# A DLRM tower on one core: nine one-hot tables instead of ten, look-ups 512 samples wide, and table loads that wait for one another

## The chip, the cores and the metric

The kernel runs on one core of a Trainium2 chip. The metric is the time on the device in microseconds (us), lower is better. A core has TensorE (PE: matrix products), VectorE (DVE), ScalarE (ACT), GpSimd (POOL) and SyncE (SP), which run side by side, each in the order of its own program, and wait for one another by semaphores; 16 DMA engines move data.

## The reference

For each of 2048 samples, 26 rows of 128 numbers are fetched from 26 tables by index (tables of 1000, 1250, 12500 or 125000 rows). With the 128 dense features they give all pairwise dot products; these and the dense features go through three layers (607 to 512 to 256 to 1). `sparse_values` holds the fetched rows, one for each sample and field.

```python
sd = jnp.einsum('bfd,bd->bf', sparse_values, dense_features)
ss = jnp.einsum('bfd,bgd->bfg', sparse_values, sparse_values)
iu, ju = jnp.triu_indices(F, k=1)
pairs = ss[:, iu, ju]
return jnp.concatenate([dense_features, sd, pairs], axis=1)
...
z = z.reshape(z.shape[0], -1)
h = jnp.concatenate([z, r_dense_features], axis=1)
h = jnp.maximum(h @ W_top1 + b_top1, 0.0)
h = jnp.maximum(h @ W_top2 + b_top2, 0.0)
y = h @ W_top3
```

All numbers are float32.

## The kernel before

The samples are cut into 16 tiles of 128, two tiles to a pair. The rows of the 26 fields reach the embedding buffer `embed` (one column a field, both tiles of a pair) in two ways.

Ten small tables (`ONE_HOT`, eight of 1000 rows, two of 1250) are looked up on TensorE. Each is loaded whole as 125 partitions of 8 or 10 rows (a chunk is one row of each partition), cast by ScalarE to its high part (`split_high`, L491) and split by VectorE into a low part (`split_low`, L678). For each chunk VectorE makes a one-hot tile by comparing the samples' indices, broadcast to all partitions by a SyncE DMA (`load_ids`, L263), with the chunk's row numbers (`one_hots`, L696). TensorE multiplies the high and the low part with it into `found` (`look_up`, L341 and L343): this is a step. A set of look-ups has 84 steps. The first set covers the first two pairs with 512 columns a step; each later set covers one pair with 256. One-hot tiles lie in a ring of 8 places of 256 columns. ScalarE copies each finished look-up to `fixed` (`keep_lookups`, L500 and L505) and later places all ten fields into `embed` (`place_fixed`, L526 and L531).

The other 16 fields are gathered row by row: GpSimd issues 256 indirect DMAs, one for each tile and field (L322), in groups of four fields, at most ten groups ahead. TensorE turns a group by transposes (`turn`, L356), and ScalarE (groups 0 and 2) or VectorE (groups 1 and 3) copies it to `embed` (`keep_turned`, L518, L519, L712).

Then TensorE multiplies each sample's fields with themselves in halves of a tile (`gram_half`, L369). ScalarE and VectorE select the products into `slots` and move them to `zpairs` (`copy_slots` L544, `lay_over` L720, `move_slots` L550 and L735), and the three layers follow (L389, L404, L414, L430).

The order of each engine is written out by hand. After the first set come seven units, one a pair, for u = 0 to 6. Unit u turns tiles a = 2u and b = 2u + 1, makes their Gram products, and runs the layers of pair u - 1. Between these parts stand the look-up steps of pair u + 2: the table `GAPS` says how many steps follow each part. Unit 6 has none, and the last two half pairs are finished behind it. At a unit's end each engine does the Gram product of b's second half, 12 steps, the third layer and 8 steps; the next unit then begins with `turn_a0`.

The table loads are issued at the start: tables 1, 3, 5, 7 by ScalarE, the others by SyncE between the loads of the indices. The tenth waits for a staging buffer to come free.

Of the kernel before, what the change touches and what calls it, by code (L numbers as in the profile page):

```python
# [9 lines left out]
F32 = mybir.dt.float32  # L10
# [9 lines left out]
NT, NP = B // TILE, B // PAIR  # L20


ONE_HOT = (2, 12, 17, 18, 19, 20, 24, 25, 0, 4)
CHUNKS = (8,) * 8 + (10,) * 2
# [5 lines left out]
RING = 8  # L30
N_STAGED = 9
N_ROWS = 10
# [19 lines left out]

FIRST_STEPS = 2 * STEPS
# [7 lines left out]
def steps_by(u, name):  # L61

    names = list(GAPS)
    return FIRST_STEPS + STEPS * min(u, NP - 2) + (
        sum(GAPS[n] for n in names[:names.index(name) + 1]) if u < NP - 2 else 0)


def step_place(step):

    width = 2 if step < FIRST_STEPS else 1  # L70
    u = 0 if width == 2 else 2 + (step - FIRST_STEPS) // STEPS
    at = (step if width == 2 else (step - FIRST_STEPS) % STEPS) // width
    k = max(k for k in range(NO) if FIRST[k] <= at)
    return u, k, at - FIRST[k], k if u == 0 else NO * (u - 1) + k


def table_end(q):

    if q < NO:
        return 2 * FIRST[q + 1]  # L80
    return FIRST_STEPS + STEPS * (q // NO - 1) + FIRST[q % NO + 1]

# [51 lines left out]
def build(nc, gather_ids, one_hot_ids, x_t, tables, w1_pairs, w_top1, b1_cols, w_top2, b2_cols, w3_cols,  # L134
          row_numbers, over_mask, identity, out):
    with ExitStack() as ctx:
# [7 lines left out]
        gathered = sb("gathered", [128, N_ROWS, 4, D], F32)  # L144
        fixed = sb("fixed", [128, NO, 2, PAIR], F32)
# [3 lines left out]
        ids_row = sb("ids_row", [128, N_IDS, 2, PAIR], I32)  # L149
        onehot = sb("onehot", [OH_K, RING, PAIR], F32R)  # L150
# [26 lines left out]
        found = [ctx.enter_context(nc.psum_tensor(f"found{i}", [128, 2, PAIR], F32)) for i in range(2)]  # L177
# [17 lines left out]
        rows_landed = [sem(f"rows_landed{i}") for i in range(N_ROWS)]  # L195
# [44 lines left out]
        def buffer_of(k):  # L240
            return k if k < N_STAGED else 4

        def load_table(engine, k):
            if k >= N_STAGED:
                engine.wait_ge(low_ready, buffer_of(k) + 1)
            engine.dma_start(table[buffer_of(k)][:, 0:CHUNKS[k], :],
# [4 lines left out]
        def _(sp):  # L251
            def load_ids(r):

                if r >= N_IDS:

                    before = r - N_IDS
                    sp.wait_ge(onehot_ready, table_end(before if before < NO else 2 * before - NO + 1))
                if r < NO:
                    ids = one_hot_ids[:, r, 0:2 * PAIR].rearrange("o (u n) -> o u n", u=2)
                else:  # L260
                    u, k = 2 + (r - NO) // (NO // 2), (r - NO) % (NO // 2)
                    ids = one_hot_ids[:, 2 * k:2 * k + 2, PAIR * u:PAIR * (u + 1)]
                sp.dma_start(ids_row[:, r % N_IDS], ids.to_broadcast([128, 2, PAIR])  # L263
                             ).then_inc(ids_loaded[r % N_IDS], 16)
# [5 lines left out]
            load_ids(0)  # L270
            load_table(sp, 0)
            load_ids(1)
            load_table(sp, 2)
            load_ids(2)
            load_table(sp, 4)
            load_ids(3)
            load_table(sp, 6)
            sp.dma_start(ident[:], identity).then_inc(consts_loaded, 16)
            sp.dma_start(mask[:], over_mask).then_inc(consts_loaded, 16)
            load_ids(4)  # L280
            load_table(sp, 8)
            load_ids(5)
# [590 lines left out]
```

## Time and profile before

| | us |
|---|---|
| median of 3 runs (432.8 to 440.32) | 437.02 |
| the profiled execution | 435.94 |
| its span, first to last instruction | 434.1 |
| busy: PE / DVE / ACT / POOL | 358.2 / 262.9 / 169.0 / 253.6 |

The profile comes from one execution. An engine's busy time counts its operations; register, branch, semaphore and DMA-issuing instructions are not in it, except for GpSimd's indirect DMAs. Matrix products are pipelined, so that one's duration is longer than the distance to the next one; the distance between the starts of two alike is what a step costs. An idle time is put down to what ended it. A letter q behind an engine's name means its queue, which issues DMAs. Clock 1.00 is TensorE's full speed, 2.4 GHz, and 0.50 is 1.2 GHz.

### The profile page before, as it was taken

Reading aid. Unit: us, or ns where it says so; the run is one execution under the profiler, and the core shown is the slowest. Engines: PE = TensorE matmul, PEld = TensorE weight load, DVE = VectorE, ACT = ScalarE, POOL = GpSimd, SP = SyncE. Lnnn points to the kernel's source line nnn. Section 1 sums busy time; section 2 is a strip of 40 time slices with the busy share of each in tenths; the row PEclk is TensorE's granted clock in tenths of the full one; section 3 lists DMA queues with packets and bytes.
Section 4 is the critical chain, followed back from the end, with each engine's and each line's share of the span. In section 5 each row is a group of like instructions: output and inputs, shape, how many; then the busy total and the mean of one; then the engine's idle time right before and its main releaser. Section 6 shows DMA issues by size and latency. Waiting matters only on the chain.

```text
span 434.1 us, 14111 instructions
## 1 busy us (share of the span) xinstructions
PE 358.2 (83%) x6104; PEld 320.2 (74%) x6104; DVE 262.9 (61%) x767; ACT 169.0 (39%) x357; POOL 253.6 (58%) x269
## 2 busy tenths in 40 slices
PE   0039877969989998999959998999899989849766
PEld 0036665759879988898959997898799877637656
DVE  0049987958896759575963869676947452221430
ACT  1023431514461537143811546154614382472331
POOL 0178877774777777737772677657773777710000
PEclk9999998979999999899989999999989989967998
DMA  3545762473342244314241424334430212200000
GB/s 104 169 158 183 205 233 77 83 241 68 89 103 79 74 80 91 89 41 92 76 79 49 74 71 100 81 60 78 98 82 26 57 52 56 57 14 3 2 2 2
DMA packets 23730, 36.65 MB, mean 84 GB/s; under 512 B 7827, under 2 KB 16147, under 8 KB 23669
## 3 DMA queue, kind: packets, MB, share of 16 engines
q1 hardware_dynamic: 14828, 16.29, 16.8%
q0 software_dynamic: 8192, 16.79, 13.9%
q10 hardware_dynamic: 650, 2.69, 1.6%
q8 instruction: 48, 0.79, 0.7%
q14 instruction: 12, 0.10, 0.1%
HBM read 35.74 MB, written 0.01 MB: 82 GB/s over the span
## 4 chain that ended last, share of the span: by engine, by line
PE 71%; DVE 10%; issue 6%; DMA 5%; ACT 5%; SPq 3%; ACTq 0%; DVEq 0%
PE found L341 17%; PE found L343 15%; PE gram L369 13%; PE acc L404 11%; PE acc L414 7%; DVE onehot L696 6%; PE turned L356 4%; PE acc L389 4%; DMA table<-in_tbl 3%; SPq L267 2%; DMA ids_row<-in_one_hot_ids 2%; DVE embed L712 2%; ACT zpairs L550 1%; DVE zpairs L735 1%; DVE low L678 1%
## 5 line engine op out<-in xcount | busy, mean ns | idle before, releaser
L322 POOL DMA_INDIRECT gathered<-in_tbl,index_all x256 | 252.5, 986 | 126.8 <-issue 74.4
L341 PE MATMUL found<-onehot,high 125*128 125x256 f32 (+1 forms) x588 | 175.9, 327 | 44.5 <-DVE onehot L696 41.5
L696 DVE TENSOR_SCALAR onehot<-ids_row,row_no 125x256 fp32r<-125x256 int32 (+1 forms) x588 | 190.7, 391 | 4.4 <-PE found L343 3.3
L343 PE MATMUL found<-onehot,low 125*128 125x256 f32 (+1 forms) x588 | 164.4, 308 | 0.8 <-issue 0.8
L341 PEld LDWEIGHTS found<-onehot,high 125*128 125x128 f32 x588 | 116.6, 198 | 54.0 <-DVE low L678 28.2
L343 PEld LDWEIGHTS found<-onehot,low 125*128 125x128 f32 x588 | 117.0, 199 | 5.1 <-issue 1.0
L369 PE MATMUL gram<-embed 128*32 128x27 f32 x4096 | 56.9, 198 | 15.7 <-issue 8.4
L369 PEld LDWEIGHTS gram<-embed 128*32 128x32 f32 x4096 | 47.8, 112 | 26.7 <-issue 21.6
L404 PE MATMUL acc<-zpairs,w1p 128*128 128x256 f32 (+1 forms) x216 | 51.9, 381 | 0.0
L404 PEld LDWEIGHTS acc<-zpairs,w1p 128*128 128x128 f32 x216 | 41.8, 210 | 5.6
L720 DVE COPY_PREDICATED slots<-mask,gram 128x192 f32<-128x192 int32 x32 | 11.9, 373 | 53.2 <-ACT slots L544 50.7
L356 PE MATMUL turned<-ident,gathered 128*128 128x128 f32 x256 | 38.6, 278 | 5.8 <-ACT embed L519 5.8
L544 ACT COPY slots<-gram 128x192 f32<-128x192 f32 x32 | 10.2, 319 | 81.9 <-PE gram L369 81.9
L531 ACT COPY embed<-fixed 128x1280 f32<-128x1280 f32 (+2 forms) x17 | 40.5, 2385 | 0.0
L743 DVE TENSOR_SCALAR h<-acc,b 128x256 f32<-128x256 f32 (+1 forms) x18 | 8.2, 454 | 49.2 <-PE acc L404 49.2
L505 ACT COPY fixed<-found 128x256 f32<-128x256 f32 x60 | 22.4, 374 | 38.3 <-PE found L343 37.8
L356 PEld LDWEIGHTS turned<-ident,gathered 128*128 128x128 f32 x256 | 30.2, 143 | 7.8 <-issue 6.4
L550 ACT COPY zpairs<-slots 32x192 f32<-32x192 f32 (+1 forms) x100 | 33.6, 336 | 1.2
L414 PE MATMUL acc<-h,w 128*128 128x256 f32 (+1 forms) x144 | 30.2, 358 | 2.2 <-DVE h L743 1.2
L712 DVE COPY embed<-turned 128x512 f32<-128x512 f32 x32 | 22.0, 686 | 16.4 <-PE turned L356 16.1
L414 PEld LDWEIGHTS acc<-h,w 128*128 128x128 f32 x144 | 24.3, 190 | 5.3 <-issue 2.8
L389 PE MATMUL acc<-dense_t,w1d 128*128 128x256 f32 (+1 forms) x72 | 22.9, 402 | 3.3 <-ACT dense_t L577 2.3
(26 smaller groups left out, 130.2 us busy)
## 6 DMA issues: line engine op xcount, KB each, us to landing
ids_row<-in_one_hot_ids SPq DMA_DIRECT2D x40, 256.0 KB
gathered<-in_tbl,index_all POOLq DMA_INDIRECT x256
table<-in_tbl ACTq DMA_DIRECT2D x4, 500.0 KB
table<-in_tbl SPq DMA_DIRECT2D x4, 500.0 KB
w1p<-in_w_pairs SPq DMA_DIRECT2D x1, 768.0 KB
dense_t<-in_x_t SPq DMA_DIRECT2D x1, 768.0 KB
table<-in_tbl SPq DMA_DIRECT2D x1, 625.0 KB
table<-in_tbl ACTq DMA_DIRECT2D x1, 625.0 KB
```

Source lines behind the costliest of these rows:

```text
L322: nc.gpsimd.indirect_dma_start(gathered[:, group % N_ROWS, n, :], None, tables[GATHERED[g]], bass.IndirectOffsetOnAxis(ap=index_all[:, gro ...
L341: nc.tensor.matmul(found[q % 2][:, 0:width, :], high[k][:, c, :], columns_of_step, start=(c == 0), stop=False)
L343: nc.tensor.matmul(found[q % 2][:, 0:width, :], low[k][:, c, :], columns_of_step, start=False, stop=(c == CHUNKS[k] - 1)).then_inc(onehot_ ...
L356: mm = nc.tensor.transpose(turned[group % 2][:, n, :], gathered[:, group % N_ROWS, n, :], ident[:])
L369: mm = nc.tensor.matmul(gram[b][QUAD * j:QUAD * (j + 1), NC * i:NC * (i + 1)], sample, sample[:, 0:NC], start=True, stop=True)
L389: nc.tensor.matmul(acc[c % 2][:, 0:wide], w1d[:, 128 * c:128 * (c + 1)], dense, start=True, stop=False)
L404: mm = nc.tensor.matmul(acc[c % 2][:, 0:wide], w1p[:, s, 128 * c:128 * (c + 1)], z, start=False, stop=(s == KCH - 1))
L414: mm = nc.tensor.matmul(acc[o][:, 0:PAIR if half_of(v) is None else TILE], w2[:, c, 128 * o:128 * (o + 1)], h1[:, c, columns(v)], start=(c ...
L531: ins = nc.scalar.copy(embed[tile % 2][:, :, NG + first:NG + end], fixed[:, first:end, tile // 2 % 2, at:at + TILE].rearrange("p f n -> p ...
L550: ins = nc.scalar.copy(zpairs[pair_of(v) % 2][QUAD * q:QUAD * (q + 1), :, 64 * j + i.start:64 * j + i.stop], slots[QUAD * j:QUAD * (j + 1) ...
L696: nc.vector.tensor_scalar(onehot[:, step % RING:step % RING + width, :], ids, row_no[0:OH_K, row:row + 1], None, ALU.is_equal).then_inc(on ...
L712: nc.vector.tensor_copy(embed[tile % 2][:, :, 4 * g:4 * (g + 1)], turned[group % 2][:].rearrange("p f n -> p n f")).then_inc(turned_kept[g ...
```

## The change

One table less is looked up by one-hot tiles: field 4 is gathered, so that there are nine one-hot tables with 74 steps a set, and 17 gathered fields. Every set is now 512 columns wide and covers two pairs; there are four sets. The ring has 6 places of 512 columns. The steps of a set are spread over two units: 40 in an even unit (u = 0, 2, 4), 34 in an odd one, and an odd unit has none behind `turn_b3`. The gathered fields are turned in five groups of 4, 4, 3, 3, 3, and GpSimd gathers at most two tiles ahead. All table loads are issued by SyncE, each followed by its table's indices; from the third on a load waits until the one two before it has landed. All one-hot tiles are made by VectorE, as before. The placing of the fixed fields for the last tile moves from the end of unit 6 to a later point of ScalarE's program. `fixed` has room for three pairs; in the set that covers pairs 2 and 3 a look-up is copied in two halves.

```diff
-ONE_HOT = (2, 12, 17, 18, 19, 20, 24, 25, 0, 4)
-CHUNKS = (8,) * 8 + (10,) * 2
+ONE_HOT = (2, 12, 17, 18, 19, 20, 24, 25, 0)
+CHUNKS = (8,) * 8 + (10,)
...
-RING = 8
+RING = 6
...
+GROUPS = (4, 4, 3, 3, 3)
...
-GAPS = {"turn_a0": 2, "turn_a1": 4, "turn_a2": 2, "turn_a3": 10, "gram_a0": 8, "layer_1a": 4, "gram_a1": 6,
-        "layer_1b": 4, "turn_b0": 2, "turn_b1": 4, "turn_b2": 2, "turn_b3": 8, "gram_b0": 4, "layer_2": 4,
-        "gram_b1": 12, "layer_3": 8}
+GAPS = {"turn_a0": (1, 1), "turn_a1": (1, 1), "turn_a2": (1, 1), "turn_a3": (1, 1), "turn_a4": (4, 5),
+        "gram_a0": (4, 5), "layer_1a": (2, 2), "gram_a1": (3, 5), "layer_1b": (2, 2),
+        "turn_b0": (1, 2), "turn_b1": (1, 2), "turn_b2": (1, 3), "turn_b3": (1, 4), "turn_b4": (4, 0),
+        "gram_b0": (2, 0), "layer_2": (2, 0), "gram_b1": (5, 0), "layer_3": (4, 0)}
...
+            for k in range(NO):
+                if k >= 2:
+
+                    sp.wait_ge(table_loaded[k - 2], 16)
+                load_table(sp, k)
+                load_ids(k)
...
-                    nc.tensor.matmul(found[q % 2][:, 0:width, :], high[k][:, c, :], columns_of_step,
+                    nc.tensor.matmul(found[q % 2][:], high[k][:, c, :], onehot[:, step % RING, :],
                                      start=(c == 0), stop=False)
...
-            for k in (1, 3, 5, 7):
-                load_table(act, k)
...
                 keep_lookups_at(u, "turn_a3")
+                if u > 0:
+                    keep_turned(a, 4)
+                keep_lookups_at(u, "turn_a4")
                 copy_slots(a, 0)
...
                 copy_slots(b, 1)
-                place_fixed(b + 2)
+                if u < NP - 2:
+                    place_fixed(b + 2)
...
             copy_slots(NT - 2, 1)
             hidden(v, 2)
+            place_fixed(NT - 1)
```

The first place is the start on SyncE. Before, the loads of indices and tables follow one another freely, and four tables are on ScalarE's queue beside them:

```order
L266 DMA index_all<-in_gather_ids 128x16x16
L267 DMA row_no<-in_row_numbers 128x8
L268 DMA counting<-in_row_numbers 128x10
L263 DMA ids_row<-in_one_hot_ids 128x512
L246 DMA table<-in_tbl 125x1024
L263 DMA ids_row<-in_one_hot_ids 128x512
L246 DMA table<-in_tbl 125x1024
```

Now, in the same place:

```order
L261 DMA index_all<-in_gather_ids 128x16x17
L262 DMA row_no<-in_row_numbers 128x8
L263 DMA counting<-in_row_numbers 128x10
L247 DMA table<-in_tbl 125x1024
L257 DMA ids_row<-in_one_hot_ids 128x512
L247 DMA table<-in_tbl 125x1024
L257 DMA ids_row<-in_one_hot_ids 128x512
L247 DMA table<-in_tbl 125x1024 [waits table_loaded0]
L257 DMA ids_row<-in_one_hot_ids 128x512
L247 DMA table<-in_tbl 125x1024 [waits table_loaded1]
L257 DMA ids_row<-in_one_hot_ids 128x512 [waits onehot_ready]
```

Table 0 stands one place earlier, the tables that ScalarE issued stand in this queue, and each load has a wait ahead of it.

The second place is ScalarE at the border of two units, from the copy of the last Gram products of unit 1 (an odd unit) to the kept groups of unit 2. Before:

```order
L544 COPY slots<-gram 128x12x16
L526 COPY embed<-dense_t 128x128x2
L531 COPY embed<-fixed 128x128x10
L505 COPY fixed<-found 128x256
L574 COPY dense_t<-acc 1x2x32 x4
L505 COPY fixed<-found 128x256
L518 COPY embed<-turned 128x128x4
L519 COPY embed<-turned 128x128x4
L550 COPY zpairs<-slots 32x3x64 x4
L519 COPY embed<-turned 128x128x4
```

Now:

```order
L539 COPY slots<-gram 128x12x16
L521 COPY embed<-dense_t 128x128x2
L526 COPY embed<-fixed 128x128x9
L569 COPY dense_t<-acc 1x2x32 x4
L512 COPY embed<-turned 128x128x4
L513 COPY embed<-turned 128x128x4
L545 COPY zpairs<-slots 32x3x64 x4
L513 COPY embed<-turned 128x128x3
L545 COPY zpairs<-slots 32x3x64 x8
L513 COPY embed<-turned 128x128x3
```

The kept look-ups (L505) are gone from this border, since no look-up step stands there, and a fifth kept group comes behind the moved slots.

## Rows read from the trace of the kernel before

**Rows 1.** The page, part 1: busy us (share of the span) xinstructions

```profile
PE 358.2 (83%) x6104; PEld 320.2 (74%) x6104; DVE 262.9 (61%) x767; ACT 169.0 (39%) x357; POOL 253.6 (58%) x269
```

**Rows 2.** Stages: length, busy PE PEld DVE ACT POOL, PEclk, DMA share, GB/s

```profile
28.20:83.30 55.10, 46.82 (x187) 36.46 (x188) 48.86 (x99) 17.20 (x23) 43.52 (x39) 0.97 0.55 161
304.80:350.90 46.10, 44.02 (x778) 40.77 (x777) 31.76 (x102) 19.65 (x43) 30.50 (x33) 0.96 0.27 65
```

**Rows 3.** Start and end of the first set in time: start us, us, engine

```profile
0.75 2.07 ACTq L246 DMA_DIRECT2D table<-in_tbl  x4
...
1.24 9.92 SPq L267 DMA_DIRECT2D row_no<-in_row_numbers  x1
...
13.64 1.33 SPq L246 DMA_DIRECT2D table<-in_tbl  x1
...
25.32 1.99 ACT L491 CAST high<-table 125x1024 fp32r<-125x1024 f32 x2 [21.19 <-DMA table<-in_tbl]
31.08 1.05 ACT L491 CAST high<-table 125x1024 fp32r<-125x1024 f32 x1 [3.77 <-DMA table<-in_tbl]
...
28.24 0.76 PE L341 MATMUL found<-onehot,high 125*128 125x512 f32 x1 [28.24 <-DVE onehot L696]
...
83.06 0.28 PE L341 MATMUL found<-onehot,high 125*128 125x256 f32 x1
```

**Rows 4.** DMA issues: size, median us from issue to landing

```profile
index_all<-in_gather_ids SPq DMA_DIRECT2D x1, 128.0 KB, 19.5
ident<-in_identity SPq DMA_DIRECT2D x1, 64.0 KB, 2.7
```

**Rows 5.** A stretch before any look-up, columns as in rows 2

```profile
4.00:6.00 2.00, 0.00 (x0) 0.00 (x0) 0.00 (x0) 0.13 (x1) 0.00 (x0) 1.00 0.36 126
```

**Rows 6.** TensorE's look-up steps of both widths in time

```profile
44.19 0.39 PE L341 MATMUL found<-onehot,high 125*128 125x512 f32 x1
...
44.64 0.39 PE L341 MATMUL found<-onehot,high 125*128 125x512 f32 x1
...
231.53 0.28 PE L341 MATMUL found<-onehot,high 125*128 125x256 f32 x1
...
231.77 0.28 PE L341 MATMUL found<-onehot,high 125*128 125x256 f32 x1
```

**Rows 7.** Waits of TensorE in units 1 to 5: us, times, longest

```profile
PE found L341 <- DVE onehot L696: 6.4, 4, 1.6
...
PE found L341 <- ACT fixed L505: 1.6, 1, 1.6
```

**Rows 8.** ScalarE at the border of units 5 and 6, in time

```profile
346.33 2.55 ACT L531 COPY embed<-fixed 128x1280 f32<-128x1280 f32 x1
...
349.04 0.84 ACT L574 COPY dense_t<-acc 1x64 f32<-1x64 f32 x4
...
351.97 0.59 ACT L519 COPY embed<-turned 128x512 f32<-128x512 f32 x1
352.45 1.43 ACT L550 COPY zpairs<-slots 32x192 f32<-32x192 f32 x4
...
354.50 2.87 ACT L550 COPY zpairs<-slots 32x192 f32<-32x192 f32 x8
```

**Rows 9.** TensorE in unit 6 and behind it, in time

```profile
350.79 1.04 PE L356 MATMUL turned<-ident,gathered 128*128 128x128 f32 x8
...
354.83 2.11 PE L369 MATMUL gram<-embed 128*32 128x27 f32 x128 [1.05 <-DVE embed L712]
...
383.53 1.73 PE L356 MATMUL turned<-ident,gathered 128*128 128x128 f32 x7 [4.00 <-ACT embed L519]
```

**Rows 10.** The chain that ended last: the last group turned

```profile
407.32 0.45 PE turned L356 x4
```

**Rows 11.** Gathers from 35 to 52.9 us, and from 300 to 345 us

```profile
L322 POOL DMA_INDIRECT gathered<-in_tbl,index_all x12 | 14.4, 1202 | 3.7 <-issue 3.7
...
L322 POOL DMA_INDIRECT gathered<-in_tbl,index_all x31 | 29.5, 952 | 15.3 <-issue 8.8 <-PE turned L356 6.5
```

More of the change, by code:

```diff
@@ L49, with gap, table_end @@
 OH_CHUNKS = 8
-FIRST_STEPS = 2 * STEPS
-GAPS = {"turn_a0": 2, "turn_a1": 4, "turn_a2": 2, "turn_a3": 10, "gram_a0": 8, "layer_1a": 4, "gram_a1": 6,
-        "layer_1b": 4, "turn_b0": 2, "turn_b1": 4, "turn_b2": 2, "turn_b3": 8, "gram_b0": 4, "layer_2": 4,
-        "gram_b1": 12, "layer_3": 8}
+GROUPS = (4, 4, 3, 3, 3)
+GROUP_AT = tuple(sum(GROUPS[:g]) for g in range(len(GROUPS)))
+N_GROUPS = len(GROUPS)
+GAPS = {"turn_a0": (1, 1), "turn_a1": (1, 1), "turn_a2": (1, 1), "turn_a3": (1, 1), "turn_a4": (4, 5),
[3 rows of a table added]
 def steps_by(u, name):
+    if u >= NP - 2:
+        return STEPS * NB
     names = list(GAPS)
-    return FIRST_STEPS + STEPS * min(u, NP - 2) + (
-        sum(GAPS[n] for n in names[:names.index(name) + 1]) if u < NP - 2 else 0)
+    done = sum(GAPS[n][u % 2] for n in names[:names.index(name) + 1])
+    return STEPS * (u // 2 + 1) + done + (sum(gap[0] for gap in GAPS.values()) if u % 2 else 0)
+def gap(u, name):
+    return GAPS[name][u % 2] if u < NP - 2 else 0
+def table_end(q):
+    return STEPS * (q // NO) + FIRST[q % NO + 1]
 def step_place(step):
-    width = 2 if step < FIRST_STEPS else 1
-    u = 0 if width == 2 else 2 + (step - FIRST_STEPS) // STEPS
-    at = (step if width == 2 else (step - FIRST_STEPS) % STEPS) // width
+    at = step % STEPS
     k = max(k for k in range(NO) if FIRST[k] <= at)
[L74 to L81, printed above, removed]
+    return k, at - FIRST[k], NO * (step // STEPS) + k
 CHUNK_AT = {OH_CHUNKS: 0, 10: OH_CHUNKS}
@@ L194, in build @@
         lookup_kept = sem("lookup_kept")
-        rows_landed = [sem(f"rows_landed{i}") for i in range(N_ROWS)]
+        rows_landed = [sem(f"rows_landed{i}") for i in range(2 * N_GROUPS)]
         turned_ready = [sem(f"turned_ready{i}") for i in range(2)]
@@ L296, in _ @@
             sp.dma_start(w3[:], w3_cols).then_inc(weights_loaded, 16)
-            for r in range(NO + N_IDS, NO + (NO // 2) * (NP - 2)):
-                load_ids(r)
+            for q in range(NO + N_IDS, NO * NB):
+                load_ids(q)
             sp.wait_ge(act_out, 4 * N_UNITS)
@@ L329, in look_up @@
             def look_up(first, end):
-                width = 2 if first < FIRST_STEPS else 1
-                for step in range(first, end, width):
-                    u, k, c, q = step_place(step)
+                for step in range(first, end):
+                    k, c, q = step_place(step)
                     if c == 0:
@@ L420, in second_layer @@
                         turn(turning, c)
+                if turning is not None:
+                    turn(turning, 4)
             def third_layer(v):
@@ L441, in _ @@
                 a, b = 2 * u, 2 * u + 1
-                for g in range(4):
+                for g in range(N_GROUPS):
                     if u > 0:
@@ L455, in _ @@
                 look_up_at(u, "layer_1b")
-                for g in range(4):
+                for g in range(N_GROUPS):
                     turn(b, g)
@@ L469, in _ @@
             v = NP - 2
-            for g in range(4):
+            for g in range(N_GROUPS):
                 turn(NT - 2, g)
```

220 lines of the change are left out of this document (101 added, 119 removed).

## The prediction

> **What bounds the kernel now.** I read the page first, then the run cut into its stages, then the start, single look-up steps and unit borders in order of time, and last the gathers.
>
> TensorE is busy 358.2 of 434.1 us [rows 1], so what moves the time is what TensorE does and where it waits. The run falls into four parts. Nothing is multiplied before 28.2: the first table lands at 25.3 and is cast there, and the first look-up starts at 28.24 [rows 3]. The first set then lasts until the 256-column steps begin at 83.06 [rows 3]; in it VectorE is busy 48.86 of 55.1 us [rows 2], making one-hot tiles and low parts. Then come unit 0 and the units 1 to 5, about 46 us each, with TensorE busy 44.02 of 46.1 at a mean clock of 0.96 [rows 2]; in units 1 to 5 it waits 6.4 us for one-hots and 1.6 for a kept look-up [rows 7]. Unit 6 starts with its transposes at 350.79 and has no look-ups [rows 9]; the last group is turned at 407.3, 26.8 us before the end [rows 10].
>
> **Why the start takes 25 us.** ScalarE issues four table loads at 0.75, and SyncE's second DMA, a small one, sits 9.92 us in issue, so that table 0 leaves at 13.64 and lands at 25.32 [rows 3]. The index list takes 19.5 us to land, where the 64 KB identity takes 2.7 [rows 4]. From 4 to 6 us the 16 DMA engines are busy a share of 0.36 and move 126 GB/s [rows 5]. I read this as five of the 16 engines full (5/16 is 0.31) with table rows at 24 to 25 GB/s each, while the others have done their part of the index list; the small DMAs wait for those five. Tables come in on them at one per 5.8 us: table 0 at 25.32, the next awaited one, with id rows and gathers in between, at 31.08 [rows 3].
>
> **The change, step by step.** The sum is made against the profiled execution: 434.1 us of span and 1.84 us around it (435.94), 1.1 below the median of the runs.
>
> *Start.* No table is queued beside the index list any more. It should drain within 4 us, and table 0 then leaves at about 5. Landing: 2.7 as for the identity, and 4.1 for 512,000 bytes at 126 GB/s, less overlap: 11.5, an estimate. That is 13.8 us earlier. If the small DMAs block SyncE by themselves, table 0 leaves about a microsecond before the 13.64 of now and lands at 19, only 6.3 earlier; I take 11.5, since by 4 us the share has fallen to that of five engines.
>
> *First set.* Two tables are in flight, so the five engines stay full: seven more tables at 5.8, and the ninth, a quarter longer, 6.9: it lands at 59.0. From landing to first look-up took 2.9 (25.32 to 28.24); a cast and a split of 1,280 columns add 0.4, ten steps at 0.455 (44.19 to 44.64 [rows 6]) are 4.6, and 0.7 stands for a slower clock: 67.6 instead of 83.06. So start and first set give 15.5, of which 13.8 is the start. VectorE alone, with nine tenths of its 48.86 [rows 2], would end the set at 11.5 + 2.9 + 44 = 58; TensorE at half speed, as in its first matmul (0.76 against 0.39 [rows 3, 6]), would end the last table 4.6 later, 72.
>
> On the pacing, the trace shows 2.7 us for a transfer that moves little [rows 4]; with two tables in flight that part lies under the other table and costs nothing. Were it to show in each of the seven loads that wait, the sum would be 19 us more, 437 instead of 418. The Trainium skill, "DMA: Bandwidth & Descriptors", section "Rules for kernel authors", says to issue a DMA early and wait for it late, so that its fixed cost is overlapped, which speaks against a wait ahead of a load; by that rule the second number is the one to fear.
>
> *Look-ups.* A 512-column step takes 0.455, a 256-column step 0.24 (231.53 to 231.77) [rows 6]; two of the latter do the work of one of the former, so width alone gives 5%, and the tenth table's removal 12%. Unit 0 goes from 84 x 0.24 = 20.2 to 40 x 0.455 = 18.2, with 0.3 back for a fifth group: -1.7. Units 1 to 5 go from 420 x 0.24 = 100.8 to 182 x 0.455 = 82.8 (34 steps in odd units, 40 in even ones): -18.0. One more transpose in each of ten tiles and a fifth hand-over cost about 0.2 each: +2.0. VectorE makes 182 tiles for 420, of twice the width, and the ring reaches 6 x 0.455 = 2.7 us ahead instead of 8 x 0.24 = 1.9; the waits of 6.4 and 1.6 [rows 7] go: -8.0.
>
> *What the shorter units uncover.* At a unit's end ScalarE places the fixed fields for the next tile (2.55, and some 0.4 for the dense columns), copies the output of the third layer (0.84), keeps group 0 (0.59 for each of two copies), moves slots (1.43), keeps group 2, moves slots (2.87) [rows 8] and now also keeps group 4, for which the Gram product waits: with nine fields, 10.4 us from the end of the last Gram product. Before, 20 look-up steps, 4.8 us, stand behind that product and 18 steps between the transposes, and group 4 does not exist. After it, an odd unit has no step left there and the next even unit 8: TensorE has 0.35 + 1.95 + 3.6 = 5.9 us of work and waits 4.6, in units 2 and 4. Odd units keep 9 steps of cover at the border and wait about 1.5, and 0.8 more before the second tile's product, which has no step ahead of it: 2.3. Sum: 2 x 4.6 + 3 x 2.3 = +16.1. So units 1 to 5 give -18.0 + 2.0 - 8.0 + 16.1 = -7.9.
>
> Unit 6 follows an odd unit without cover: from its first transpose to its first Gram product took 4.0 (350.79 to 354.83) and will take 9.9: +5.9; the fifth group costs 0.3 once more. On the other side the placing for tile 15 moves out of the way of the wait of 4.00 us at 383.53 [rows 9]; beside the fifth group's chain some 1.5 of that is left as a gain, an estimate. Sum +4.7.
>
> For the clock I add 2.0: TensorE idles some 3 us at each even border, and the stages with idle stretches have means of 0.96 and 0.97 against full speed, 2.4 GHz [rows 2].
>
> *Gathers.* 272 instead of 256, each 0.952 busy and 0.30 to the next: 1.25 [rows 11]. They may be two tiles ahead. Tile 3 must wait for the transposes of tile 1, some 20 us into unit 0, at 87.6; thirteen tiles of 17 at 1.25 end at 364, and TensorE wants the last group at 389. They cost nothing while TensorE is no faster than that.
>
> Sum: -13.8 - 1.7 - 1.7 - 7.9 + 4.7 + 2.0 = -18.4; span 415.7, time 417.5, say **418**, 4% below the median.
>
> **The rivals.**
>
> *The border costs nothing.* If ScalarE is already through its chain when TensorE comes (it is busy 19.65 of 46.1 us [rows 2]), the 16.1 and 6.2 fall out: 395. Then the gathers set the end as well: 364 + 2.7 to land + 26.8 from the last group + 1.84 = 395. For it: before, ScalarE was the cause of one wait of 1.6 us only. Against it: the chain is a plain sum of rows on one in-order engine. With half of it: 406.
>
> *The loads starve the first set.* Each paced load shows its 2.7 us: 7 x 2.7 = 19 more, 437; with half of them, 428. For it: every load now hangs on another's landing, and id rows wait for one-hot tiles in the same queue. Against it: two tables are in flight. If table 0 lands at 19 alone: 425.
>
> *Gathers become slow, and the kernel slower.* Under 512-column one-hot tiles a gather took 1.202 + 0.30 = 1.50 (35 to 52.9 us), against 1.25 beside 256-column ones [rows 11]. At 1.50 the thirteen tiles end at 87.6 + 221 x 1.50 = 419, and the time is 419 + 2.7 + 26.8 + 1.84 = 450. It decides from a pitch of about 1.35, at which the last group lands when TensorE wants it. Against it: the 1.50 stands where VectorE is nearly always busy, 48.86 of 55.1 [rows 2], with table splits in between; in the units it was busy 31.76 of 46.1 and gets less to do. The Trainium skill, "SBUF — State Buffer", section "Who interferes with whom", states that a VectorE instruction in a 2-port mode and GpSimd exclude each other for the whole instruction; by that a longer one-hot tile holds a gather longer, and the longer gathers of the first set agree (1.202 against 0.952).
>
> **How the numbers follow.** Forecast, 410 to 428: 0.60. Border cheap, 395 to 409: 0.20. Loads starve, 426 to 438: 0.13. Gathers slow, 440 to 453: 0.05. Rest, from clock and fetch stalls, near 440: 0.02. A measurement of this kernel tells about 2% from no change, so faster is below 428.3 and slower above 445.8. Faster: nearly all of the first, all of the second, a fifth of the third: 0.81. Slower: most of the fourth: 0.05. Same: 0.14. The range from 399 to 434 leaves out the lowest third of the second case, the top third of the third, the fourth and the rest, about 0.18.
>
> **What the new profile would show.** Right: the index list lands before 6 us, table 0 near 11.5; casts about 5.8 apart; the first 74 steps end near 68; TensorE waits for ScalarE's kept groups at the even borders, about 3 us for group 0 and 1 for group 4; hardly a wait for one-hots after the first set; gathers end near 365. Wrong: SyncE stuck on its second DMA without any table queued; casts 7 us or more apart; borders without waits; GpSimd never waiting for TensorE and gathers above 1.35 apart.

## The result, and the profile after

The changed kernel takes 417.75 us (median of 4, 416.67 to 418.39), the kernel before 435.86 beside it (432.8 to 440.32): a ratio of 0.9605, interval 0.9541 to 0.9668. The forecast was 418. The total came out, and its parts did not: the start and the first set gave 6.8 us less than forecast and unit 6 cost 3.4 more, while unit 0 and units 1 to 5 gave 6.4 and 3.9 more and the rest and the clock together came out 1.2 better. That they cancel so nearly is luck.

The page of the kernel after, busy time by engine, answers to [rows 1]:

```profile
PE 336.1 (81%) x5536; PEld 271.4 (65%) x5536; DVE 203.4 (49%) x474; ACT 164.8 (40%) x347; POOL 285.1 (69%) x285
```

Now the stages after: first set, unit 0, units 1 to 5, unit 6, the rest (columns as in [rows 2]):

```profile
15.90:74.40 58.50, 42.89 (x162) 32.83 (x163) 41.31 (x87) 15.96 (x21) 47.22 (x38) 0.94 0.64 190
74.40:103.60 29.20, 27.43 (x613) 21.90 (x612) 21.15 (x52) 14.97 (x25) 18.63 (x18) 1.00 0.41 106
103.60:322.20 218.60, 200.73 (x3415) 161.18 (x3413) 117.34 (x272) 91.99 (x196) 168.01 (x167) 0.98 0.30 76
322.20:359.40 37.20, 25.50 (x616) 20.70 (x610) 7.74 (x19) 16.50 (x35) 28.06 (x31) 0.86 0.21 54
359.40:414.40 55.00, 39.58 (x739) 34.76 (x738) 13.90 (x43) 23.02 (x68) 12.97 (x14) 0.86 0.08 20
```

And the same four stages behind the first set in the kernel before:

```profile
83.10:120.40 37.30, 32.41 (x698) 30.35 (x697) 29.44 (x95) 15.40 (x24) 25.15 (x26) 0.91 0.45 126
120.40:350.80 230.40, 216.85 (x3883) 200.22 (x3882) 161.51 (x513) 98.22 (x215) 154.98 (x164) 0.98 0.34 75
350.80:378.40 27.60, 23.35 (x610) 19.49 (x608) 7.33 (x17) 12.81 (x27) 20.52 (x23) 0.94 0.20 54
378.40:434.10 55.70, 38.93 (x743) 33.86 (x736) 14.10 (x43) 22.16 (x66) 2.32 (x3) 0.84 0.02 6
```

Set beside the forecast, in us:

| stage | before | after | gain | forecast |
|---|---|---|---|---|
| start and first set, end | 83.1 | 74.4 | -8.7 | -15.5 |
| unit 0 | 37.3 | 29.2 | -8.1 | -1.7 |
| units 1 to 5 | 230.4 | 218.6 | -11.8 | -7.9 |
| unit 6 | 27.6 | 37.2 | +9.6 | +6.2 |
| the rest | 55.7 | 55.0 | -0.7 | -1.5 |
| clock, inside the stages | | | | +2.0 |
| sum | | | -19.7 | -18.4 |

The start after, in time: SyncE's small DMA, table 0, GpSimd's first gather, and ScalarE's casts of the tables 0, 5, 6, 7 and 8.

```profile
1.24 1.30 SPq L262 DMA_DIRECT2D row_no<-in_row_numbers  x1
...
3.06 0.38 SPq L247 DMA_DIRECT2D table<-in_tbl  x1
```

```profile
4.29 1.09 POOL L314 DMA_INDIRECT gathered<-in_tbl,index_all  x1 [2.27 <-DMA index_all<-in_gather_ids]
```

```profile
12.99 1.04 ACT L483 CAST high<-table 125x1024 fp32r<-125x1024 f32 x1 [10.96 <-DMA table<-in_tbl]
...
42.77 1.05 ACT L483 CAST high<-table 125x1024 fp32r<-125x1024 f32 x1 [4.02 <-DMA table<-in_tbl]
48.78 1.05 ACT L483 CAST high<-table 125x1024 fp32r<-125x1024 f32 x1 [4.48 <-DMA table<-in_tbl]
57.97 1.04 ACT L483 CAST high<-table 125x1024 fp32r<-125x1024 f32 x1 [7.65 <-DMA table<-in_tbl]
66.43 1.26 ACT L483 CAST high<-table 125x1280 fp32r<-125x1280 f32 x1 [5.97 <-DMA table<-in_tbl]
```

The small DMA takes 1.30 in issue instead of 9.92 [rows 3], and the index list has landed at 4.3 instead of some 20 [rows 4]. Casts come 6 us apart up to table 6, and then 9.2 and 8.5.

TensorE's waits after, in units 1 to 5 (answers to [rows 7]) and then in unit 6:

```profile
PE gram L359 <- issue: 7.2, 6, 2.2
PE turned L345 <- ACT embed L513: 5.2, 2, 2.6
PE gram L359 <- ACT embed L513: 3.3, 3, 1.2
PE found L331 <- DVE onehot L693: 0.5, 1, 0.5
```

```profile
PE turned L345 <- ACT embed L513: 6.0, 4, 3.8
PE gram L359 <- issue: 4.5, 2, 2.6
PE gram L359 <- ACT embed L513: 0.9, 1, 0.9
```

One-hots are hardly waited for any more (0.5). TensorE waits for ScalarE's kept groups at the borders instead. The "issue" ahead of Gram products, which the view puts down to no engine, is of two kinds. Unit 2 shows both: a copy of ScalarE, and TensorE's Gram product behind it:

```profile
153.11 0.60 ACT L513 COPY embed<-turned 128x384 f32<-128x384 f32 x1
```

```profile
153.81 1.74 PE L359 MATMUL gram<-embed 128*32 128x27 f32 x118 [1.14 <-issue]
157.75 0.36 PE L359 MATMUL gram<-embed 128*32 128x27 f32 x10 [2.21 <-issue]
```

The product starts 0.10 us behind the end of that copy, which is the fifth kept group, so its 1.14 is a wait for ScalarE after all. Four of the six idle times in units 1 to 5, 3.1 us together, are like that, each 0.10 behind such a copy, and so is the 2.59 in unit 6 (the lines below: 331.67 + 0.59, and 332.36). The 2.21 stands inside a product, behind 118 of its 128, where no engine is waited for. Such stalls are 4.1 us of the 7.2 in units 1 to 5 and 1.9 of the 4.5 in unit 6.

ScalarE at the border of units 5 and 6 shows the chain (answers to [rows 8]), and below it TensorE's transposes and its first Gram product there:

```profile
322.96 2.14 ACT L526 COPY embed<-fixed 128x1152 f32<-128x1152 f32 x1
325.00 0.84 ACT L569 COPY dense_t<-acc 1x64 f32<-1x64 f32 x4
325.87 0.58 ACT L512 COPY embed<-turned 128x512 f32<-128x512 f32 x1
...
328.78 2.87 ACT L545 COPY zpairs<-slots 32x192 f32<-32x192 f32 x8
331.67 0.59 ACT L513 COPY embed<-turned 128x384 f32<-128x384 f32 x1
```

```profile
322.23 1.09 PE L345 MATMUL turned<-ident,gathered 128*128 128x128 f32 x8
327.09 0.85 PE L345 MATMUL turned<-ident,gathered 128*128 128x128 f32 x6 [3.77 <-ACT embed L513]
...
332.36 2.18 PE L359 MATMUL gram<-embed 128*32 128x27 f32 x128 [2.59 <-issue]
```

Last, GpSimd's gathers: beside the first set, in units 1 to 5, and the last one.

```profile
L314 POOL DMA_INDIRECT gathered<-in_tbl,index_all x38 | 50.0, 1315 | 11.6 <-issue 11.6
```

```profile
L314 POOL DMA_INDIRECT gathered<-in_tbl,index_all x167 | 169.7, 1016 | 50.9 <-issue 50.0 <-PE turned L345 0.9
```

```profile
375.38 0.94 POOL L314 DMA_INDIRECT gathered<-in_tbl,index_all  x1 [0.30 <-issue]
```

### The profile page after: what moved, and what is told of

Same layout as the page of the kernel before. It is cut to its first block, busy times and chain, and to the rows that moved or that the text cites. A ratio compares the mean times of both kernels' runs of the same rounds, so it can differ in the third digit from the quotient of the medians.

```text
span 414.4 us, 12570 instructions
## 1 busy us (share of the span) xinstructions
PE 336.1 (81%) x5536; PEld 271.4 (65%) x5536; DVE 203.4 (49%) x474; ACT 164.8 (40%) x347; POOL 285.1 (69%) x285
## 4 chain that ended last, share of the span: by engine, by line
PE 68%; DMA 15%; ACT 8%; issue 7%; DVE 1%; SPq 1%; ACTq 0%
DMA table<-in_tbl 15%; PE found L331 14%; PE gram L359 13%; PE found L333 13%; PE acc L394 11%; PE acc L404 6%; PE turned L345 6%; PE acc L379 4%; ACT embed L513 2%; ACT zpairs L545 1%; ACT embed L526 1%; ACT dense_t L569 1%; ACT embed L512 1%; PE acc L422 0%; ACT slots L539 0%
## 5 line engine op out<-in xcount | busy, mean ns | idle before, releaser
L314 POOL DMA_INDIRECT gathered<-in_tbl,index_all x272 | 284.1, 1044 | 90.2 <-issue 80.8
L331 PE MATMUL found<-onehot,high 125*128 125x512 f32 x296 | 130.7, 442 | 28.2 <-DVE onehot L693 28.2
L693 DVE TENSOR_SCALAR onehot<-ids_row,row_no 125x512 fp32r<-125x512 int32 x296 | 131.5, 495 | 14.7 <-PE found L333 13.7
L333 PE MATMUL found<-onehot,low 125*128 125x512 f32 x296 | 120.6, 407 | 0.0
L331 PEld LDWEIGHTS found<-onehot,high 125*128 125x128 f32 x296 | 58.6, 198 | 40.7 <-DVE low L681 15.9
L333 PEld LDWEIGHTS found<-onehot,low 125*128 125x128 f32 x296 | 58.8, 198 | 10.4 <-issue 0.7
L394 PE MATMUL acc<-zpairs,w1p 128*128 128x256 f32 (+1 forms) x216 | 52.9, 388 | 0.0
L526 ACT COPY embed<-fixed 128x1152 f32<-128x1152 f32 (+2 forms) x17 | 36.4, 2142 | 0.0
L513 ACT COPY embed<-turned 128x384 f32<-128x384 f32 (+1 forms) x48 | 26.8, 559 | 16.1 <-PE turned L345 14.7
L483 ACT CAST high<-table 125x1024 fp32r<-125x1024 f32 (+1 forms) x9 | 9.6, 1070 | 52.0 <-DMA table<-in_tbl 52.0
L707 DVE COPY embed<-turned 128x512 f32<-128x512 f32 (+1 forms) x32 | 20.5, 642 | 16.7 <-PE turned L345 16.5
## 6 DMA issues: line engine op xcount, KB each, us to landing
dense_t<-in_x_t SPq DMA_DIRECT2D x1, 256.0 KB, 18.4
```

What stands on the lines that cost most here:

```text
L314: nc.gpsimd.indirect_dma_start(gathered[:, tile % 2, r, :], None, tables[GATHERED[r]], bass.IndirectOffsetOnAxis(ap=index_all[:, tile, r:r ...
L331: nc.tensor.matmul(found[q % 2][:], high[k][:, c, :], onehot[:, step % RING, :], start=(c == 0), stop=False)
L333: nc.tensor.matmul(found[q % 2][:], low[k][:, c, :], onehot[:, step % RING, :], start=False, stop=(c == CHUNKS[k] - 1)).then_inc(onehot_us ...
L394: mm = nc.tensor.matmul(acc[c % 2][:, 0:wide], w1p[:, s, 128 * c:128 * (c + 1)], z, start=False, stop=(s == KCH - 1))
L513: nc.scalar.copy(embed[tile % 2][:, :, GROUP_AT[g]:GROUP_AT[g] + GROUPS[g]], turned[group % 2][:, 0:GROUPS[g]].rearrange("p f n -> p n f") ...
L526: ins = nc.scalar.copy(embed[tile % 2][:, :, NG + first:NG + end], fixed[:, first:end, tile // 2 % 3, at:at + TILE].rearrange("p f n -> p ...
```

## The experiments

Ratios are to the kernel before, run on the same chip beside each. The changed kernel itself, run again, gave another first set and another ratio; that is the yardstick, so it stands first.

**The changed kernel again.** No edit.

> The changed kernel unaltered, beside the others of this set of runs on the same chip. Expected 415 to 419; it says how far its first set (74.4), with the eighth and ninth casts at 58.0 and 66.4, differs from one execution to the next: 1 us or less if the DMA engines take their loads in the same order each time, 2 to 4 us (78.0 was seen with the same code in this stretch) if not.

414.87 (412.57 to 416.55), ratio 0.9491, interval 0.9411 to 0.9572. Its first set ended at 77.3 instead of 74.4, with the last casts at 58.9 and 67.7, and its span was still 414.1. So the end of the first set wanders by 3 us, and with two medians of 417.75 and 414.87, a difference under some 3 us to either is not told apart here.

**The start alone, in the kernel before.**

```diff
-            for k in (1, 3, 5, 7):
-                load_table(act, k)
...
+            for k in range(NO):
+                if k >= 2:
+                    sp.wait_ge(table_loaded[k - 2], 16)
+                load_table(sp, k)
+                load_ids(k)
```

> The kernel before (ten tables, 256-column look-ups in the units) with the start of the changed kernel alone: all ten table loads on SyncE, each followed by its index rows, from the third on behind the landing of the one two before. Both theories: index list landed near 4, table 0 cast near 13 instead of 25.3. Theory A, the first look-up's delay is a pure loss (so the prediction had it): the first set keeps its 55 us and ends near 71 instead of 83.1, time about 424 (-12). Theory B, the first set is bound by its table loads once they are paced: casts 6 us apart as in the changed kernel, ten tables end at 13 + 8 x 6 + 8 + 9 + 8 = about 84 to 86, so the start alone gives nothing, 434 to 438, and the changed kernel's gain in this stretch is the table that it leaves out.

430.92 against 433.97, ratio 0.9949, interval 0.9914 to 0.9983: 2.2 us, between 0.7 and 3.7. Table 0 was cast at 12.6 and the look-ups began at 15.5, as hoped, and the first set ended at 80.5 instead of 83.06 [rows 3]. Theory A asked for -12; theory B's nothing is nearly what came.

**The start undone, in the changed kernel.**

```diff
-                if k >= 2:
-                    sp.wait_ge(table_loaded[k - 2], 16)
-                load_table(sp, k)
+                if k % 2 == 0:
+                    load_table(sp, k)
                 load_ids(k)
...
+            for k in (1, 3, 5, 7):
+                load_table(act, k)
             split_high(0)
```

> The changed kernel with its start as before: tables 1, 3, 5, 7 on ScalarE's queue at once, 0, 2, 4, 6, 8 on SyncE between the index rows, no pacing. Both theories: index list landed at 19 to 21, first cast near 25. Theory A (the delay is a pure loss): the first set ends 12 us later than the 74.4 of the changed kernel, time about 430. Theory B (the paced loads bind the set): the tables are there sooner one after another, nine tables at 5.5 us (55.1 us for ten before) from 28.2 end near 78, +3.5, time about 421.

421.51 (415.87 to 422.77), ratio 0.9688, interval 0.9546 to 0.983. TensorE's first look-up, the transposes right behind the first set, and the first and the last cast:

```profile
28.21 0.76 PE L329 MATMUL found<-onehot,high 125*128 125x512 f32 x1 [28.21 <-DVE onehot L693]
```

```profile
72.58 0.49 PE L343 MATMUL turned<-ident,gathered 128*128 128x128 f32 x3
```

```profile
25.29 1.99 ACT L481 CAST high<-table 125x1024 fp32r<-125x1024 f32 x2 [21.35 <-DMA table<-in_tbl]
...
59.35 1.27 ACT L481 CAST high<-table 125x1280 fp32r<-125x1280 f32 x1 [4.70 <-DMA table<-in_tbl]
```

The look-ups start 12 us later and the set ends earlier, at 72.6: nine tables in 44.4 us, 4.9 each, with VectorE busy 41.1. The last table lands 7 us before the changed kernel's. This is theory B, beyond its own number. The median is 3.8 and 6.6 above the two of the changed kernel, but the interval holds the changed kernel's ratio of 0.9605, so a loss is not clear of noise. In the trace, what is lost is lost later, on rows that come late:

```profile
PE turned L343 <- DMA gathered<-in_tbl,index_all: 13.8, 8, 3.2
```

**Gathers late, loads as changed.** This asks whether the late index list alone does that.

```diff
             pool.wait_ge(index_loaded, 16)
+            pool.wait_ge(table_loaded[1], 16)
```

> The changed kernel, but GpSimd's first gather waits until the second table has landed (19 us instead of 4.3); the loads are as they were. Theory, the early index list pays through the gathers: 12 fewer are done when unit 0 begins, GpSimd hardly waits for TensorE any more, TensorE waits for rows some 10 to 14 us in many places (13.8 with the whole start undone), time 419 to 423. Rival, what the whole undone start cost (421.5) came from the order of the table loads, and the gathers catch up, since GpSimd waits 7 to 14 us for TensorE now: 414 to 418.

416.01, ratio 0.9566, interval 0.9485 to 0.9646: no loss. The first gather started at 17.4, GpSimd waited 0.6 us for TensorE instead of 7.2, and rows were not among TensorE's long waits. The tables came earlier, too: the last cast stood at 62.9 instead of 66.4, and the first set ended at 71.3. So the gathers that an early index list lets start slow the table loads beside them. The rival holds: 13 us later is just what the gathers can bear. With the start undone they begin later still, near 21; that these few microseconds alone make its 13.8 was not tried.

**No pacing.** The wait ahead of each table load is taken out.

```diff
-                if k >= 2:
-                    sp.wait_ge(table_loaded[k - 2], 16)
```

> The changed kernel without the waits ahead of the table loads; they stay on SyncE, behind the index list, with the index rows between them. Index list at 4 as before in both theories. Theory, pacing keeps the first set short by landing table 0 early: without it tables 0 to 2 share the engines, table 0 lands at about 20, and the set ends at 15 + 13 + 44 = 72 or later, no gain, 416 to 420. Rival, pacing starves it (two loads in flight, casts 6 apart where VectorE and TensorE need 4.9 a table with the tables there): without it the set is bound by VectorE from about 20 on and ends near 66, 8 us earlier; GpSimd, which waits for TensorE only 7 us, then gives most of it back at rows that are not there: 412 to 415.

413.29, ratio 0.9469, interval 0.94 to 0.9538: as the changed kernel beside it (414.87), with casts at 13.3, 18.9, 24.9, ..., 59.7 and 67.2. Neither theory came true. Tables 2 and 3 were issued at 5.2 and 8.9 instead of 12.8 and 19.1 beside it, and from there on, where the index rows in the same queue wait for one-hot tiles, the tables were issued some 5 us earlier each. They still came 6 us apart. The pacing does nothing for or against.

**Weights later**, and then **nothing but tables**: two steps on why tables 7 and 8 are late.

```diff
-            sp.dma_start(w1d[:], w_top1[0:D, :]).then_inc(weights_loaded, 16)
...
             sp.wait_ge(low_ready, NO)
...
+            sp.dma_start(w1d[:], w_top1[0:D, :]).then_inc(weights_loaded, 16)
```

> The changed kernel with w1d, b1 and w1p (about 1 MB) loaded behind the first set instead of behind the last table load. Theory: these loads made tables 7 and 8 land 9.2 and 8.5 us after the one before instead of 6.0 and 6.9; without them the casts come at 55 and 62, the first set ends 4.8 us earlier, and units keep their length: about 413. Rival: the loads only move, unit 0 becomes longer by what the set gains (its gathers and dense columns wait for them), or VectorE holds the set: 416 to 418.

412.31, ratio 0.9535, interval 0.9468 to 0.9602. That is near the 413 of the theory, but not by its mechanism: the casts stayed at 58.3 and 66.5 and the set ended at 76.1. The theory that the weights delay the tables fell. In the second run the first dense columns went behind table 3 as well:

> As the run with the weights later, and the first 512 columns of the dense features are loaded behind the fourth table instead of behind the ninth, so that nothing but index rows and gathers is left beside tables 7 and 8. Moving the weights alone left the casts at 58.3 and 66.5. Theory, the dense columns delay the tables beside them: casts 7 and 8 near 55 and 62, and the casts behind 20 us later by up to 3; the set ends 2 to 4 earlier. Rival, the last loads are late by themselves (fewer index rows behind them to wait for, all nine in one queue): casts again near 58 and 66.

414.06, ratio 0.9477, interval 0.9407 to 0.9547. The casts of tables 7 and 8 (that of table 6 stood at 49.81):

```profile
57.29 1.05 ACT L483 CAST high<-table 125x1024 fp32r<-125x1024 f32 x1 [5.95 <-DMA table<-in_tbl]
64.49 1.26 ACT L483 CAST high<-table 125x1280 fp32r<-125x1280 f32 x1 [4.70 <-DMA table<-in_tbl]
```

They come 1.6 and 3.2 us earlier than in the changed kernel beside it, and 0.7 and 1.9 earlier than in its first execution. So the dense columns are probably a part of it; why table 7 still takes 7.5 where the others take 6 stays open. The time did not move.

**The bulk loads back in unit 0.**

```diff
             sp.wait_ge(low_ready, NO)
+            sp.wait_ge(onehot_ready, STEPS + RING + 4)
```

> The changed kernel with the bulk loads that stand behind the first set (w1d_last, 768 KB of dense columns, w2, w3) held back until ten one-hot tiles later, some 4 us into unit 0, where the kernel before has them (DMA share 1.02 to 1.06 from 89 to 93, an issue stall of TensorE of 3.7 us, then half clock to 99). Theory, the bulk made that stall and so 6 of the 8.2 us by which unit 0 became shorter: unit 0 grows from 29.2 to 33 to 36, time 421 to 424. Rival, the stall has to do with the number of TensorE's instructions (84 narrow steps in unit 0 before, 40 wide ones now) or with where its program is fetched: unit 0 stays within 1.5 us of 29.2, 417 to 419.

421.19, ratio 0.9634, interval 0.954 to 0.9727, 6.3 above the changed kernel beside it. Unit 0 runs from 80.0 to 113.0, 33.0 instead of 28.7; that it starts 2.7 later is the first set, which wanders by as much without this edit. Stretches of unit 0 (columns as in [rows 2]), and TensorE's Gram product there:

```profile
88.00:90.00 2.00, 0.61 (x24) 0.28 (x23) 0.00 (x0) 0.00 (x0) 0.00 (x0) 1.00 1.00 303
90.00:92.00 2.00, 1.06 (x107) 1.02 (x106) 1.10 (x3) 0.00 (x0) 0.00 (x0) 1.00 0.95 261
92.00:94.00 2.00, 2.00 (x9) 1.58 (x6) 1.60 (x6) 0.45 (x2) 0.00 (x0) 0.56 0.09 32
```

```profile
90.94 1.10 PE L360 MATMUL gram<-embed 128*32 128x27 f32 x106 [2.33 <-issue]
```

With the DMA engines full (share 0.95 to 1.00), TensorE stops in the middle of a Gram product after 22 of 128 products, and goes on near half speed for a while. The kernel before has the same in the same unit, behind 123 products: 3.7 us of "issue" ahead of 93.7, and the DMA share at 1.02 to 1.06 from 89 to 93. So the theory holds, with a smaller number: 4 of the 8.1 us of unit 0, not 6, come from bulk loads that moved out of it.

**Narrow look-ups.** Each wide step behind the first set is made by two pairs of 256-column products.

```diff
-                    nc.tensor.matmul(found[q % 2][:], high[k][:, c, :], onehot[:, step % RING, :],
+                    halves = (slice(0, SET),) if q < NO else (slice(0, PAIR), slice(PAIR, SET))
+                    for at in halves:
+                        nc.tensor.matmul(found[q % 2][:, at], high[k][:, c, :], onehot[:, step % RING, at],
```

> The changed kernel with each 512-column look-up step behind the first set made by four products of 256 columns instead of two of 512 (222 steps, 444 products more). Theory, by the rows of the kernel before two narrow steps take 0.48 where a wide one takes 0.455: 222 x 0.025 = 5.5 more, of which 1.0 in unit 0, time 419 to 422. Rival, the width is worth more than its rows say, because every product more is fetched and issued (unit 0 had an issue stall and 84 narrow steps before): unit 0 grows by 3 or more and the time goes to 425 to 430. Second rival, TensorE waits for other engines often enough to hide it: 415 to 417.

411.87 (408.97 to 414.39), ratio 0.9475, interval 0.9393 to 0.9558: no loss, which the theory did not allow. TensorE's waits in units 1 to 5, and that stretch as in [rows 2]:

```profile
PE gram L362 <- ACT embed L516: 3.2, 3, 1.1
PE gram L362 <- issue: 1.7, 3, 0.6
```

```profile
104.80:317.30 212.50, 200.87 (x3779) 184.44 (x3777) 116.58 (x271) 92.11 (x196) 163.12 (x163) 0.98 0.29 77
```

TensorE is as busy as with wide steps (200.87 against 200.73), and the stage is 6 us shorter: "issue" ahead of Gram products fell from 7.2 to 1.7. The three idle times left all stand ahead of a whole product, behind a kept group; the stalls inside products, 4.1 before, are gone from these units. Unit 0 was 1.4 longer.

**The placing later.** The odd tile's fixed fields are placed in its own unit, behind the fifth kept group.

```diff
-                if u < NP - 2:
-                    place_fixed(b + 2)
...
                     keep_turned(a, 4)
+                    place_fixed(a + 1)
```

> The changed kernel with the placing of the fixed fields for an odd tile (ScalarE, 2.95 us) moved from the end of a unit to the next unit, behind the fifth kept group. Theory, ScalarE's border chain makes the waits of TensorE: 2.6 in units 2 and 4, 1.1 in units 1, 3, 5 and some 3 of 4.7 in unit 6 go, 5.2 + 3.3 + 3 = 11, time about 407; fixed waits may come back for half of it where the copied products are late: 412. Rival, the waits only move to the copy of the Gram products and the layer behind them, or the gathers (272, last one at 374) take over: 415 to 418.

410.87 (409.81 to 413.67), ratio 0.9501, interval 0.9427 to 0.9574. In units 1 to 5 the waits for kept groups ahead of transposes fell from 5.2 to 0.6, in unit 6 from 6.0 to 3.6. Unit 2 went from 50.5 to 46.8, unit 4 from 46.1 to 43.6, unit 6 from 37.2 to 35.1. The chain is what TensorE waits for. But the 1.1 ahead of the second tile's Gram product in odd units stayed, and the waits for the fifth kept group in units 1 to 5 rose from 3.1 to 4.3, and the gain, 4.0 to 6.9, was about half of the 11 that was expected.

**Keep first.** The placing later, loads as with nothing but tables, and the moved slots behind the fifth kept group.

```diff
                     keep_turned(a, 4)
+                    for j in range(3):
+                        move_slots(u - 1, j)
+                    if u < NP - 2:
+                        place_fixed(a + 1)
```

> The changed kernel with the weights and the dense columns as in the run with nothing but tables, the odd tile placed behind the fifth kept group as in the run that places later, and ScalarE's moved slots of the pair before put behind that kept group as well (4.3 us more out of the way of the Gram product; in unit 6 the placing stands behind the second hidden part). Theory, ScalarE's border chain is what holds the Gram product: the waits of TensorE for kept groups (6.7 with the placing moved) fall below 3, of which 1 to 2 come back ahead of the first layer; time 405 to 409, against 410.9 with the placing alone. Rival, the first layer then waits for the moved slots as long as the Gram product did, 410 to 413.

409.78, four times between 403.76 and 411.03, too far apart for an interval; all four lie below every run of both kernels. Units 1 to 5, unit 6 and the rest, and TensorE's waits behind unit 5:

```profile
104.80:307.50 202.70, 194.24 (x3415) 157.60 (x3413) 114.66 (x272) 94.41 (x199) 155.43 (x156) 1.00 0.30 78
307.50:347.70 40.20, 29.46 (x618) 23.34 (x611) 7.71 (x19) 16.48 (x36) 30.21 (x32) 0.75 0.20 54
347.70:407.00 59.30, 41.08 (x744) 35.37 (x738) 14.11 (x43) 22.91 (x68) 20.78 (x22) 0.83 0.11 28
```

```profile
PE turned L345 <- DMA gathered<-in_tbl,index_all: 8.8, 5, 3.2
PE turned L345 <- ACT embed L513: 3.8, 3, 1.4
```

Units 1 to 5 give 15.9 us, and unit 6 and the rest take 7.3 of it back: TensorE now waits for rows. The last gather started at 374.0, hardly earlier than in the changed kernel.

**Fewer gathers.** Is GpSimd now the bound? On top of keep first, this kernel leaves out the gathers of the seventeenth field, whose rows are then zeros, so that its output is not the reference's; it serves for its time alone.

```diff
-                    for r in range(GROUP_AT[g], GROUP_AT[g] + GROUPS[g]):
+                    for r in range(GROUP_AT[g], min(GROUP_AT[g] + GROUPS[g], NG - 1)):
```

> As the run that keeps first (409.8), with the gather of the seventeenth field left out: 256 instead of 272 gathers, that field's rows are zeros. In that run TensorE waits 8.8 us for rows in the last two units and behind them, GpSimd's last gather is at 374, as in the changed kernel, and the units 1 to 5 are 16 us shorter, of which only a part reached the end. Theory, GpSimd's chain of gathers has become the bound: 16 gathers of 1.3 us less end it 16 to 21 us earlier, the 8.8 us of waiting for rows go, and so do the stretches at half clock behind them, time 398 to 402. Rival, the end is set by ScalarE's chain in unit 6 and the tail whenever the rows come: 406 to 410.

398.76 (median of 5), ratio 0.9192, interval 0.9158 to 0.9226, as the theory has it. The profiled execution took 408.59, the other four 397.46 to 399.04; of its trace only this is used, that rows are not among TensorE's long waits and the last gather starts at 360.4 instead of 374.0.

## Why the prediction was right in its total, and where it was wrong

**The start** (-13.8, the largest term) is the step that failed. The mechanism was seen rightly: five engines full of table rows, the small DMA held behind them, the index list late; all of that went. But "start and first set give 15.5, of which 13.8 is the start" took the first look-up's delay for a loss of the whole. Alone, the start gave 2.2; undone, it left the end of the set no later (72.6 instead of 74.4). The kernel before had not lost its first 25 us: until 25.3 it moved 140 GB/s with four gathers begun, the changed kernel 144 with fifteen, and tables that came in meanwhile lay ready later. So ScalarE, which casts them, waited twice for tables before, with ten to cast, and nine times after, with nine:

```profile
ACT high L491 <- DMA table<-in_tbl: 25.0, 2, 21.2
```

```profile
ACT high L483 <- DMA table<-in_tbl: 52.0, 9, 11.0
```

From 35 to 45 us VectorE was busy 10.00 of 10.00 us before, and 6.69 after. What bounds the set has changed from VectorE to the table loads. Landing table 0 early then only spreads the look-ups: they wait for the next table, 11.8 us in seven waits for one-hots behind the first look-up. The gathers, which begin 16 us earlier beside the loads, are a part of it, as the run with late gathers shows. Most of what the set gained came with the tenth table (the ring changed, too): 10.5 with the old start, 3 to 6 with the new one. The prediction had priced it at 1.7 with everything else of that set.

**The landing of the last table** (59.0) came 7.4 later, at 66.4, and that is where the sum lost its 6.8: table 0 is 1.5 of it, the gaps of 9.2 and 8.5 most of the rest. Weights do not make them, dense columns probably make some.

**The pacing.** No load showed its 2.7 us. The Trainium skill, "DMA: Bandwidth & Descriptors", section "Rules for kernel authors", which spoke for the second number, found nothing to save here: without the waits the loads left 4 to 10 us earlier, and the tables came no sooner (last cast 67.2, and 67.7 beside it).

**Unit 0** (-1.7, measured -8.1): the term counted look-up steps and left out a stall of the kernel before. Its bulk loads fell into a Gram product there, and putting them back cost 4 us. The Trainium skill, "Runtime: NRT & Kernel Launch", section "Instruction fetch mechanics", says that an engine's program is streamed in by a DMA queue in blocks of 16 KiB, 256 instructions, and that this is mostly hidden. The trace agrees on the blocks: the profile's page of the kernel after has such a queue, with 43 packets and 0.70 MB, 16 KB each. It also shows where a block is not hidden. In the 14 traces TensorE stalls 72 times for over 0.5 us between Gram products or inside one with no semaphore to wait for. Counted over TensorE's records, all 72 stand, within one instruction, at the same place of a block of 256 instructions, and all end 1.2 to 1.6 us behind the landing of one of these packets. In the run with the bulk loads the packet started 4.1 us after TensorE had begun the block ahead of it, in the changed kernel at the same place 0.8, and there TensorE did not stall. So the stall is a fetch that came late beside the bulk loads. Some 2.4 of the 8.1 are in neither the term nor this stall, and stay open. It comes late at other places too, as in unit 5, where the packet started some 8 us after the block ahead was begun, at a DMA share of only 0.20; why, stays open.

**Units 1 to 5** (-7.9, measured -11.8), by terms. Look-ups and fifth groups, -16.0: TensorE's busy time fell by 16.1, right; but the part put down to the width is not there, as narrow steps keep TensorE as busy. One-hots and kept look-ups, -8.0: 0.5 is left of it, right. Borders, +16.1: the waits for kept groups come to 11.6, the 3.1 of "issue" among them, at the places named, so the mechanism was right and the term too large by 4.5; units 2 and 4 waited 3.7 and 2.6 where 4.6 was forecast, and the odd units 1.7 to 1.9 where 2.3 was. What was not forecast: the stalls inside Gram products, 3.2 before and 4.1 now. The sum of these, -16.1 - 7.5 + 11.6 + 0.9 = -11.1, is close to the stage. Keeping the groups first gave 15.9 more, since with the waits (5.2 to 0.6 ahead of transposes, 3.1 to nothing for the fifth group) went stalls (4.1 to 3.1) and slow stretches (clock 0.98 to 1.00, busy 200.7 to 194.2).

**Unit 6** (+6.2, measured +9.6): from its first transpose to its first Gram product it takes 10.1, where 9.9 was forecast. The other 3.4 were not forecast: a stall of 1.9 inside a Gram product is in them, and the clock was 0.86 instead of 0.94.

**Gathers** were to end at 364, and the last one started at 375.4: one takes 1016 ns in units 1 to 5 where 952 was used [rows 11], and with 0.30 to the next that is 1.32, near the 1.35 from which the prediction saw them decide. Beside the first set one took 1315 ns under one-hot tiles of the same width, so the width alone does not make it; what does was not tried. They cost nothing, as forecast, but by little: a first gather 13 us later is borne, and a TensorE that is 16 us faster waits for them. The rival with cheap borders had named this bound.

## What to carry to other kernels

Before you book a late first item as lost time, ask what bounds the stretch behind it: if that is a rate (loads, or another engine), an earlier first item is spread out, and only less work or a faster rate shortens it. Where a border waits for one in-order engine, put what TensorE needs next ahead of what it needs later, and look at once at who is next: here it was the gathers. Keep bulk loads out of stretches with many short products. Where a view puts an idle time down to no engine, look at what ended just before it.

## What the runs showed of the hardware that was not expected

- TensorE stalled 2.3 us within one Gram product while the DMA engines' share was 0.95 to 1.00 and it waited for no engine; the granted clock was 0.56 right behind it. All 72 such stalls of over 0.5 us, in 14 traces, stand at one place of a block of 256 instructions and end 1.2 to 1.6 us behind a packet on the instruction queue.
- Wide look-ups, two products of 512 columns instead of four of 256, left its busy time in units 1 to 5 as it was (200.7 and 200.9) and raised its "issue" idling ahead of Gram products from 1.7 to 7.2 us. 4.1 of the 7.2 are such stalls, and with narrow look-ups none is left there. More products, fewer stalls: the number of instructions alone does not explain it. Where in the program the blocks begin changes with it; that this is the cause was not tried.
- The same program ended its first set at 74.4 and at 77.3 us in two executions, and its spans were 414.4 and 414.1.
